# Graph attention: two tiles of rows block by block in turn, with rings of seven blocks, in place of one tile after the other

### What does this kernel compute?

```python
q = x @ W_q.T + b_q
k = x @ W_k.T + b_k
v = x @ W_v.T + b_v
z = (1.0 / math.sqrt(512)) * (q @ k.T)
spare_z = z * adj
spare_z = jnp.where(spare_z == 0.0, -10000.0, spare_z)
attn = jax.nn.softmax(spare_z, axis=1)
out = _layernorm(x + jax.nn.relu(attn @ v), axis=-1)   # eps 1e-5
```

### Which lines change?

The unit of work becomes an item s, one block of one of the pair's two tiles, in the order of ITEMS: even tile block 0, odd 3, odd 0, even 3, and so on, last the 255-wide block of both. Adjacency is loaded block by block into a ring of seven (item s when item s - 7 has been taken), and turned probabilities go into a ring of seven slots (item s when V's product has done with item s - 7). V's product comes 18 steps behind the scores; a step does half a block's chunks for both tiles, each chunk's V against the even and then the odd tile, in the block order 0, 3, 1, 4, 2, 5, 6. G is held twice for each tile and made at step 3 of a pair. Both tiles of a pair are evicted and normalised together. The padding of the last block is in probs, and the loops of TensorE and ScalarE are unrolled.

```diff
--- before.py
+++ after.py
@@ -44,19 +44,23 @@
     chunks = [-(-w // P) for w in width]
     NB = BLOCKS * BLK
     STEPS = 2 * BLOCKS
-    LAG_V = 2 * BLOCKS
...
-    assert TILES % 2 == 0 and BLOCKS % 2 == 1 and D == BLK
+    HALF = BLOCKS // 2
+
+
+    ITEMS = [item for n in range(HALF) for item in ((0, n), (1, n + HALF), (1, n), (0, n + HALF))]
+    ITEMS += [(0, BLOCKS - 1), (1, BLOCKS - 1)]
+    V_BLOCKS = [b for n in range(HALF) for b in (n, n + HALF)] + [BLOCKS - 1]
+    V_CHUNKS = [b * (BLK // P) + i for b in V_BLOCKS for i in range(chunks[b])]
+    COUNT = PAIRS * STEPS
+
+    LAG_F, LAG_E, LAG_V = 1, STEPS, STEPS + 4
+    LAG_S, LAG_N = 2 * STEPS, LAG_V + STEPS
+    LEAD_A = 5
+    LAST_STEP = LAG_N + COUNT
+    G_STEP, G_TAKE_STEPS = 3, (5, 7)
+    RING, STAGES = BLOCKS, 4
+    assert STEPS % RING == 0
+    assert TILES % 2 == 0 and BLOCKS % 2 == 1 and D == BLK and chunks[-1] == 2
...
-        adj_t = [sbuf(f"adj_t{i}", [P, N], f32) for i in range(2)]
+        adj_ring = sbuf("adj_ring", [P, RING * BLK], f32)
+        adj_t = [adj_ring[:, i * BLK:(i + 1) * BLK] for i in range(RING)]
+        spare = sbuf("spare", [P, KD * D], f32)
         probs = [sbuf(f"probs{i}", [P, NB], f32) for i in range(2)]
         x_in = [sbuf(f"x_in{i}", [P, D], f32) for i in range(2)]
         y = [sbuf(f"y{i}", [P, D], f32) for i in range(2)]
-        G = [sbuf(f"G{i}", [P, KD, 2, P], f16) for i in range(2)]
+        G = [[sbuf(f"G{i}{odd}", [P, KD, 2, P], f16) for odd in range(2)] for i in range(2)]
         exp_bias = [sbuf(f"exp_bias{i}", [P, 1], f32) for i in range(2)]
...
+        sums = [[sbuf(f"sums{i}{odd}", [P, BLOCKS], f32) for odd in range(2)] for i in range(2)]
 
 
         stage = [sbuf(f"stage{i}", [P, 2, BLK], f16) for i in range(STAGES)]
-        stage_last = sbuf("stage_last", [P, 2, chunks[-1] * P], f16)
-
-        pT_all = sbuf("pT", [P, 2 * P * sum(chunks)], f16)
-        pT = [pT_all[:, b * 2 * BLK:b * 2 * BLK + 2 * P * chunks[b]].rearrange("p (h c r) -> p h c r", h=2, r=P)
-              for b in range(BLOCKS)]
+        pT_all = sbuf("pT", [P, RING * 2 * BLK], f16)
 
         g_full = sbuf("g_full", [P, KD, P], f32)
...
+        def item_of(s):
+
+            p, i = divmod(s, STEPS)
+            odd, b = ITEMS[i]
+            return p, odd, b
+
+        def known(s):
+
+            return 0 <= s < COUNT
+
+        def columns_of(b):
+            return slice(b * BLK, b * BLK + width[b])
+
+        def padded(b):
+            return slice(b * BLK, b * BLK + chunks[b] * P)
+
+        def pT_of(s):
+
+            b = item_of(s)[2]
+            at = s % RING * 2 * BLK
+            return pT_all[:, at:at + 2 * chunks[b] * P].rearrange("p (h c r) -> p h c r", h=2, r=P)
+
+        def stage_of(s):
+            b = item_of(s)[2]
+            return stage[s % STAGES][:, :, :].rearrange("p h n -> p (h n)")[:, 0:2 * chunks[b] * P].rearrange(
+                "p (h n) -> p h n", h=2)
+
+        def turned_p(s):
+
+            return 16 * (s // RING + 1)
+
+        def v_steps_to(s):
+
+            p, _, b = item_of(s)
+            return p * STEPS + 2 * V_BLOCKS.index(b) + 2
+
+        def adj_landed(s):
+
+            return 16 * sum(len(pieces(2 * item_of(i)[0] + item_of(i)[1])) for i in range(s % RING, s + 1, RING))
...
-            def load_adj(t, odd):
-                wait(sp, scores_taken, BLOCKS * (t - 1))
+            def load_adj(s):
+                p, odd, b = item_of(s)
+                wait(sp, scores_taken, s + 1 - RING)
+                t = 2 * p + odd
                 for first, rows in pieces(t):
-                    sp.dma_start(adj_t[odd][first:first + rows, 0:N], adj[bass.ds(t * P + first, rows), :]
-                                 ).then_inc(adj_loaded[odd], 16)
+                    sp.dma_start(adj_t[s % RING][first:first + rows, 0:width[b]],
+                                 adj[t * P + first:t * P + first + rows, columns_of(b)]
+                                 ).then_inc(adj_loaded[s % RING], 16)
...
+            def transpose_block(s):
+
+                sp.wait_ge(p_low, s + 1)
+                if s >= RING:
+                    sp.wait_ge(v_step_done, v_steps_to(s - RING))
+                sp.dma_start(pT_of(s).rearrange("p h c r -> p (h c) r"), stage_of(s).rearrange("p h n -> p (h n)"),
+                             transpose=True).then_inc(pT_landed[s % RING], 16)
+
+            def sp_step(s):
+                ahead = s + LEAD_A
+                if known(ahead) and ahead >= RING:
+                    load_adj(ahead)
+                if known(s - LAG_E):
+                    transpose_block(s - LAG_E)
+                p, j = divmod(s - LAG_N, STEPS)
+                if s >= LAG_N and j in (3, 4):
+                    odd = j - 3
+                    store(2 * p + odd, odd)
+                    if 2 * p + odd + 2 < TILES:
+                        load_residual(2 * p + odd + 2, odd)
 
             sp.wait_ge(wv_transposed, KD)
-            load_adj(0, 0)
-            load_residual(0, 0)
-            load_residual(1, 1)
+            for s in range(KD):
+                load_adj(s)
+            for odd in range(2):
+                load_residual(odd, odd)
             sp.wait_ge(a_product, KD)
-            sp.wait_ge(g_bias_product, 1)
-            load_adj(1, 1)
-            for p in range(PAIRS + 2):
-                for j in range(STEPS):
-                    sp_step(p, j)
+            for s in range(KD, RING):
+                load_adj(s)
+            for s in range(LAST_STEP):
+                sp_step(s)
...
+                if p >= 2:
+                    act.wait_ge(scores_ready, (p - 1) * STEPS)
...
-            def scale_adj(t, odd, b):
...
-                copy(stage_of(odd, b)[:, 0, 0:width[b]], probs[odd][:, b * BLK:b * BLK + width[b]]).then_inc(p_high, 1)
+                copy(G[p % 2][odd][:, :, 0, :], g_full[:, :, :]).then_inc(g_high, 1)
+
+            def scale_adj(s):
+                b = item_of(s)[2]
+                act.wait_ge(adj_loaded[s % RING], adj_landed(s))
+                own = adj_t[s % RING][:, 0:width[b]]
+                copy(own, own, KAPPA).then_inc(adj_scaled, 1)
+
+            def exponentials(s):
+                p, odd, b = item_of(s)
+                act.wait_ge(bias_ready, 2 * p + odd + 1)
+                if p >= 2:
+                    act.wait_ge(sums_taken, 2 * (p - 2) + odd + 1)
+                own = probs[odd][:, columns_of(b)]
+                nc.scalar.activation(own, own, ACT.Exp, bias=exp_bias[odd][:, :], scale=-FILL,
+                                     accum_out=sums[p % 2][odd][:, b:b + 1]).then_inc(probs_ready, 1)
+
+            def high_halves(s):
+                _, odd, b = item_of(s)
+                act.wait_ge(probs_ready, s + 1)
+                if s >= STAGES:
+                    act.wait_ge(pT_landed[(s - STAGES) % RING], turned_p(s - STAGES))
+                copy(stage_of(s)[:, 0, :], probs[odd][:, padded(b)]).then_inc(p_high, 1)
...
-            def act_step(p, j):
...
-                    act_step(p, j)
+            def act_step(s):
+                if known(s):
+                    scale_adj(s)
+                p, j = divmod(s, STEPS)
+                if j in G_TAKE_STEPS and p + 1 < PAIRS:
+                    take_g(p + 1, G_TAKE_STEPS.index(j))
+                if known(s - LAG_E):
+                    exponentials(s - LAG_E)
+                    high_halves(s - LAG_E)
+
+            for s in range(LAST_STEP):
+                act_step(s)
...
-            def fill_scores(t, odd, b):
-
-                s = BLOCKS * t + b
-                w = width[b]
-                cols = slice(b * BLK, b * BLK + w)
+            def fill_scores(s):
+
+                p, odd, b = item_of(s)
+                t = 2 * p + odd
                 dve.wait_ge(scores_ready, s + 1)
                 dve.wait_ge(adj_scaled, s + 1)
-                u = probs[odd][:, cols]
-                nc.vector.scalar_tensor_tensor(out=u, in0=score_bank[SCORE_BANK[BLOCKS * odd + b]][:, 0:w],
-                                               scalar=r_all[:, bass.ds(t, 1)], in1=adj_t[odd][:, cols],
+                wait(dve, p_low, s + 1 - LAG_E)
+                u = probs[odd][:, columns_of(b)]
+                nc.vector.scalar_tensor_tensor(out=u, in0=score_bank[SCORE_BANK[s % STEPS]][:, 0:width[b]],
...
-            def low_halves(t, odd, b):
-                dve.wait_ge(p_high, BLOCKS * t + b + 1)
-                own = stage_of(odd, b)
-                nc.vector.tensor_tensor(own[:, 1, 0:width[b]], probs[odd][:, b * BLK:b * BLK + width[b]],
-                                        own[:, 0, 0:width[b]], ALU.subtract).then_inc(p_low, 1)
...
+            def low_halves(s):
+                _, odd, b = item_of(s)
+                dve.wait_ge(p_high, s + 1)
+                own = stage_of(s)
+                nc.vector.tensor_tensor(own[:, 1, :], probs[odd][:, padded(b)], own[:, 0, :], ALU.subtract
+                                        ).then_inc(p_low, 1)
...
```

(240 more changed lines are left out.)

50 lines of the change are left out of this document (18 added, 32 removed).

### What did one profiled run look like?

How to read it: one execution, slowest core, us unless ns; L and a number is a source line. 1 busy time by engine, 2 the same in 40 slices (tenths; PEclk the granted TensorE clock), 3 DMA queues, 4 the chain that set the end, 5 groups by cost and what they waited for, 6 DMA issues and landing times.

```text
span 1043.8 us, 14266 instructions
## 1 busy us (share of the span) xinstructions
PE 1031.3 (99%) x5240; PEld 515.1 (49%) x5240; DVE 625.7 (60%) x1172; ACT 415.6 (40%) x956; POOL 15.4 (1%) x33
## 2 busy tenths in 40 slices
PE   8999999999999999999999999999999999999997
PEld 4445544544544545445445445445454454454443
DVE  6883776466466556664664665665556646746652
ACT  4554463253244333523532543344334335324330
POOL 0000000000000000000000000000000000000000
PEclk9999999999999999999999999999999999999999
DMA  9983354255245335442552553454445425436351
GB/s 268 206 175 118 86 131 116 62 136 140 58 116 141 100 79 132 121 118 63 131 137 43 136 136 87 91 134 112 88 112 131 111 60 141 131 57 124 70 104 45
DMA packets 220106, 118.63 MB, mean 114 GB/s; under 512 B 205100, under 2 KB 205100, under 8 KB 216745
## 3 DMA queue, kind: packets, MB, share of 16 engines
q1 hardware_dynamic: 217436, 113.48, 45.4%
q10 hardware_dynamic: 2636, 4.75, 1.5%
HBM read 61.32 MB, written 6.81 MB: 65 GB/s over the span
## 4 chain that ended last, share of the span: by engine, by line
PE 95%; issue 2%; DMA 1%; DVE 1%; SPq 1%; ACT 0%; POOLq 0%; POOL 0%; ACTq 0%; DVEq 0%
PE bank L711 32%; PE bank L713 32%; PE bank L712 32%; DMA xT<-stage 1%; DMA pT<-in_x_dram 1%; ACT V L354 0%; SPq L261 0%; SPq L258 0%; DVE y L531 0%; DVE V L537 0%; PE bank L719 0%; PE bank L763 0%; PE bank L754 0%; SPq L250 0%; DVE stage L525 0%
## 5 line engine op out<-in xcount | busy, mean ns | idle before, releaser
L613 DVE SCALAR_TENSOR_TENSOR probs<-bank,r_all,adj_t 128x512 f32<-128x512 f32 (+1 forms) x182 | 129.6, 712 | 344.7 <-PE bank L713 344.5
L711 PE MATMUL bank<-xT,G 128*128 128x512 f16 (+1 forms) x728 | 264.9, 364 | 0.0
L712 PE MATMUL bank<-xT,G 128*128 128x512 f16 (+1 forms) x728 | 264.8, 364 | 0.0
L713 PE MATMUL bank<-xT,G 128*128 128x512 f16 (+1 forms) x728 | 264.8, 364 | 0.0
L711 PE MATMUL bank<-V,pT 128*128 128x512 f16 x676 | 256.2, 379 | 0.0
L712 PE MATMUL bank<-V,pT 128*128 128x512 f16 x676 | 256.2, 379 | 0.0
L713 PE MATMUL bank<-V,pT 128*128 128x512 f16 x676 | 256.2, 379 | 0.0
L462 ACT ACTIVATE probs<-probs,exp_bias 128x512 f32<-128x512 f32 (+1 forms) x182 | 123.3, 678 | 287.6 <-DVE exp_bias L630 287.6
L354 ACT ACTIVATE stage<-probs 128x512 f16<-128x512 f32 x168 | 105.7, 629 | 87.2 <-DMA pT<-stage 77.2
L354 ACT ACTIVATE adj_t<-adj_t 128x512 f32<-128x512 f32 (+1 forms) x182 | 105.4, 585 | 71.7 <-DMA adj_t<-in_adj_dram 71.7
L617 DVE SCALAR_TENSOR_TENSOR probs<-probs 128x512 f32<-128x512 f32 (+1 forms) x182 | 119.0, 654 | 6.3
(11 more groups left out here) (86 smaller groups left out, 625.5 us busy)
## 6 DMA issues: line engine op xcount, KB each, us to landing
adj_t<-in_adj_dram SPq DMA_DIRECT2D x25, 1663.5 KB, 7.5
x_in<-in_x_dram SPq DMA_DIRECT2D x27, 256.0 KB, 2.9
out_dram<-y SPq DMA_DIRECT2D x25, 256.0 KB, 2.2
pT<-stage SPq DMA_TRANSPOSE x156, 3.1
probs<-in_x_dram ACTq DMA_DIRECT2D x8, 256.0 KB, 3.6
adj_t<-in_adj_dram SPq DMA_DIRECT2D x1, 1455.6 KB, 8.6
x_in<-in_x_dram ACTq DMA_DIRECT2D x5, 256.0 KB, 3.3
adj_t<-in_L_gnn_W_v_dram SPq DMA_DIRECT2D x4, 256.0 KB, 3.9
```

What stands on the lines that cost most here:

```text
L613: nc.vector.scalar_tensor_tensor(out=u, in0=score_bank[SCORE_BANK[BLOCKS * odd + b]][:, 0:w], scalar=r_all[:, bass.ds(t, 1)], in1=adj_t[od ...
L711: nc.tensor.matmul(dst, lhs[0], rhs[0], start=(j == 0), stop=False)
L712: nc.tensor.matmul(dst, lhs[0], rhs[1], start=False, stop=False)
L713: return nc.tensor.matmul(dst, lhs[1], rhs[0], start=False, stop=(j == n - 1))
```

### How fast was the old version?

| | |
|---|---|
| time, median of 3 | 1045.53 us (1044.77 to 1046.23) |
| profiled execution: time | 1045.63 us |
| its span | 1043.8 us |
| TensorE busy | 1031.3 us (99%) |
| VectorE busy | 625.7 us (60%) |
| ScalarE busy | 415.6 us (40%) |
| granted clock of TensorE, mean | 0.998 |
| DMA, mean rate | 114 GB/s |
| matmuls of V's product / of scores, 512 / of scores, 255 columns | 2028 / 1872 / 312 |
| VectorE on one block: take, fill, minimum, low half (means) | 0.712, 0.654, 0.640, 0.684 us |

### Faster or slower?

New time over old: 1.0025, so close to no change.

The kernel after takes 1047.85 us (median of 9, 1047.05 to 1049.10), the kernel before 1045.56 us (median of 9). The ratio is 1.0025, 95% interval 1.0015 to 1.0036: slower by 2.3 us (1.6 to 3.8).

A forecast was written before the change was run, and what follows sets the result against it. The kernel was taken to be bound by TensorE at its full 2.4 GHz level. Terms of +2.7, +0.5 and +0.4 us made 1045.5 + 3.6 = 1049.1 us, range 1046.8 to 1056.

The forecast's parts named there:

- the steady part: Between the ends, inside the pairs: TensorE wholly busy, same number of matmuls, no new waits expected.
- the last pair's end: After the last product: a second eviction, a second residual and statistics chain and two normalisations exposed, +2.7 us.
- The second eviction: After the last product: both tiles end together, so one more eviction is exposed, 0.75 us.
- two normalisations: After the last product: 0.15 us more exposed for the normalisations of both tiles.
- The second cause: Last pair's first V step: its second turned block waits for a ring slot and landing, +0.5 us, estimated.
- The third term: At the start: the odd tile's G is needed at the second block instead of the eighth, +0.4 us, estimated.
- The rival that I named: V's 2028 products start 0.214 instead of 0.216 us apart by alternating banks, worth 4.4 us, 1044.7 us; faster 0.06.
- The slow side that I named: Inside the pairs: a ring slot missed once per pair, costing 1 to 2 us thirteen times; no separate chance given.

### Why was the prediction right?

Three things were forecast: that nothing is won or lost in the steady part, that the last pair's end costs 2.7 us, and that two small waits cost 0.5 and 0.4 us; in sum +3.6 us, to 1049.1. Measured was +2.3 us (1.6 to 3.8), to 1047.85. The first two held; of the two waits one had the wrong cause and size, and the other was not there.

**The main cause is the end of the last pair.** When both tiles end with the last matmul, two evictions and two chains of residual and statistics lie behind it, where before only one of each did. From the last matmul's start to the last normalisation's it is 6.29 us after and 3.75 before: 2.54 us, forecast 2.7. With the even tile's last 18 matmuls drawn ahead of the odd tile's the stretch was 3.75 us again, and the ratio to the kernel before fell from 1.0025 to 1.0005. The parts were not sized quite as forecast. The second eviction put the first residual off by 0.54 us (forecast 0.75), and from the first residual to the second it is 1.74 us (forecast 1.8). The 0.15 us forecast for two normalisations was another thing: the even tile's normalisation ran while GpSimd worked on the odd tile's 1 / sqrt(variance), and the last normalisation waited 0.23 us longer for that, which took 0.78 us instead of 0.55.

**The second cause was mis-named.** I forecast 0.5 us before V's first step of the last pair, from a ring slot that comes free late. TensorE lost 1.16 us there, and what came last was the eviction: a sum must leave its bank before the next pair may write it, and TensorE went on 0.15 us after the even tile's had. In the steady part 12 scores matmuls (2.6 us) stand between a pair's last V product and the next pair's first, and cover this; at the end there are no scores left, and the forecast had no term for it. The slot wait was real, and sized well, but hidden: with two other banks for the last pair, TensorE lost 0.47 us, up to the landing of the turned block (landed at 1002.24, next matmul at 1002.33 us).

**The third term was next to nothing.** I forecast 0.4 us because the odd tile's G is needed at the second block. In the kernel after, G's low half for the odd tile ran from 99.75 to 100.44 us. The odd tile's first weight load waited for it until 100.49, and its first scores matmul started 0.24 us after the one before instead of 0.216: 0.02 us lost, though with nothing to spare. These lines of VectorE and TensorE show it:
```profile
99.75 0.69 DVE L601 TENSOR_TENSOR G<-g_full,G 128x512 f16<-128x512 f32 x1 [1.93 <-ACT G L366]
...
100.26 0.38 PE L720 MATMUL bank<-xT,G 128*128 128x512 f16 x1
...
100.50 0.39 PE L718 MATMUL bank<-xT,G 128*128 128x512 f16 x1
```

**The steady part was right.** With the order put back to tile after tile, and the rings of seven blocks, the longer lag and the unrolled loops kept, the kernel took 1045.02 us, ratio 0.9994 (0.9985 to 1.0002), and from first scores matmul to last matmul 938.49 us against 938.48 before. The rival that I named, that alternating two output banks lets V's matmuls start closer, did not come. The granted clock was 1.00 (the 2.4 GHz level), and the starts stay about 0.216 us apart where the product passes from one bank to the other (1004.32, 1004.53, then 1004.75, 1004.96 us). Over the whole stretch the kernel after is 1.19 us longer, which its two gaps of 1.16 and 0.02 us account for, where that rival would have made it 4.4 us shorter. The Trainium skill, "TensorE: Matmul & The Clock Gate", section "Wait — 56ns, not 53.3ns?", gives 215.7 ns from start to start for 512 columns at that clock, N / 2.4 GHz and a fixed 2.5 ns; this trace agrees, before and after. That figure has no term for the output bank. The slow side that I named, a slot missed once per pair, did not come either: TensorE waits once behind the first stage. At 1 to 2 us thirteen times it would also have lain outside the range that I gave.

In the traces the terms make 2.54 + 1.16 + 0.02 = 3.7 us, near the 3.6 that I gave. That nearness is in part luck: 0.5 and 0.4 us were forecast for two waits that were 1.16 and 0.02. The medians moved by 2.3 us, inside whose interval 3.7 still lies. From the first scores matmul to the last matmul the traces repeat closely: 938.5 us in both kernels that go tile after tile, 939.7 in both interleaved ones that keep the full wait between the last two pairs, 939.0 in both with the free banks. So what traces and medians disagree on lies ahead of the scores, whose start moved between 96.3 and 99.8 us from trace to trace. Whether that is chance or an effect of the change on the first stage stays open.

### What carries over to other kernels?

Where one engine is full from end to end, and a new order of the same work adds no wait in the middle, it is won or lost at the ends. Ask what lies behind the last instruction, and which wait was covered by work of the next round that the last round no longer has. Finishing two tiles together puts a second chain behind the last matmul (here 2.5 us more); let one of them end early enough (here 18 matmuls, 3.9 us, for a chain of 3.8 us). When two releases come close together, taking the last away shows the other, here 0.7 us of 1.16.

### What did the runs show of the hardware?

GpSimd's power of 128x1 values (the tile's 1 / sqrt(variance)) took 0.55 us in some places and 0.78 to 0.95 us in others, and at the end the last normalisation waits for it. Timeline of GpSimd, kernel after, then the kernel with the even tile first, where VectorE was idle beside both:
```profile
1041.26 0.95 POOL L359 TENSOR_TENSOR rstd<-var_eps,minus_half 128x1 f32<-128x1 f32 x1 [30.52 <-DVE var_eps L671]
1043.02 0.78 POOL L359 TENSOR_TENSOR rstd<-var_eps,minus_half 128x1 f32<-128x1 f32 x1 [0.81 <-DVE var_eps L671]
```
```profile
1036.06 0.55 POOL L359 TENSOR_TENSOR rstd<-var_eps,minus_half 128x1 f32<-128x1 f32 x1 [26.09 <-DVE var_eps L671]
1039.94 0.55 POOL L359 TENSOR_TENSOR rstd<-var_eps,minus_half 128x1 f32<-128x1 f32 x1 [3.34 <-DVE var_eps L671]
```
A busy VectorE alone does not do it; what it runs goes with the time. In the kernel before, 25 of the 26 powers took 0.55 us, 23 of them beside VectorE's take of the scores (one operand in a PSUM bank, one 512-column operand in SBUF). The one that took longer, 0.93 us at 1007.30, ran beside a subtraction of two 512-column SBUF operands (1007.13). In the kernel after, the 11 beside the take took 0.55 us, the 13 that began beside a normalisation (one SBUF operand, float32) 0.78 us, and the 2 beside a residual or a subtraction, with two SBUF operands, 0.93 and 0.95 us. A power in the middle of the kernel before, timelines of GpSimd and VectorE:
```profile
507.97 0.55 POOL L348 TENSOR_TENSOR rstd<-var_eps,minus_half 128x1 f32<-128x1 f32 x1 [38.38 <-DVE var_eps L666]
```
```profile
508.15 0.75 DVE L613 SCALAR_TENSOR_TENSOR probs<-bank,r_all,adj_t 128x512 f32<-128x512 f32 x1 [0.25 <-PE bank L713]
```
The Trainium skill, "SBUF — State Buffer", section "SBUF: two separate sides", says that a VectorE instruction with two SBUF inputs (against a GpSimd instruction that reads SBUF), or in a 2-port performance mode, and a GpSimd instruction take a shared pair of ports under an exclusive lock, held for a whole instruction, and that the other blocks. The times beside the take and beside the two-operand instructions fit that; whether the normalisation runs in such a mode no trace shows. No run changed VectorE's instruction alone, so the cause is not shown by an experiment. GpSimd's spans are rough besides.
